# Another order for the prologue of an attention and feed-forward kernel: key stores by piece, one query half alone, split projections between single maxima

**Profile.** The page is one execution under the profiler, slowest core; times in us unless marked ns, Lnnn a source line. Parts: engine busy times, 40 slices in busy tenths (PEclk is TensorE's granted clock), DMA queues, the critical chain, the costliest instruction groups (busy, mean ns, idle before and its releaser), DMA issues. The chain is left out here.

```text
span 797.5 us, 18204 instructions
## 1 busy us (share of the span) xinstructions
PE 751.7 (94%) x7116; PEld 249.3 (31%) x7116; DVE 717.5 (90%) x878; ACT 646.8 (81%) x1189; POOL 151.2 (19%) x222
## 2 busy tenths in 40 slices
PE   7786899999999999999999999999999999999996
PEld 4533322222222222222222222222222223335554
DVE  4957899999999999999999999999999998677556
ACT  4334599999999999999999999999999998874442
POOL 5413152636100000000000000000000001234444
PEclk9779599999999999999999999999999999999998
DMA  5875302020000001000000000000000000000001
GB/s 154 273 199 126 88 23 76 22 76 23 23 23 23 22 23 38 26 23 22 23 23 22 23 23 23 23 23 23 23 23 22 23 3 2 2 1 1 28 28 53
DMA packets 22165, 33.84 MB, mean 42 GB/s; under 512 B 5760, under 2 KB 17920, under 8 KB 21504
## 3 DMA queue, kind: packets, MB, share of 16 engines
q1 hardware_dynamic: 21104, 27.44, 12.9%
q10 hardware_dynamic: 976, 5.24, 1.8%
HBM read 21.92 MB, written 9.96 MB: 40 GB/s over the span
## 5 line engine op out<-in xcount | busy, mean ns | idle before, releaser
L783 DVE TENSOR_REDUCE mx<-ps 128x1 f32<-128x1024 f32 x512 | 586.9, 1216 | 14.3 <-PE ps L1120 13.9
L654 ACT ACTIVATE prob<-ps 128x512 f32<-128x512 f32 x1024 | 556.4, 597 | 48.6 <-PE ps L1154 35.8
L1168 PE MATMUL ps<-prob,vop 128*32 128x256 f32 x4096 | 327.6, 392 | 9.9 <-ACT acc_sb L643 9.9
L1154 PE MATMUL ps<-qop,kop 51*128 51x512 bf16 x1024 | 310.3, 385 | 1.6 <-DVE attn L810 0.8
L1120 PE MATMUL ps<-kop,qop 48*128 48x512 f16 x1024 | 304.5, 390 | 4.9 <-DMA qop<-q_pieces 2.2
L1168 PEld LDWEIGHTS ps<-prob,vop 128*32 128x32 f32 x4096 | 81.1, 108 | 216.7 <-issue 108.4
L1154 PEld LDWEIGHTS ps<-qop,kop 51*128 51x128 f16 x1024 | 60.5, 94 | 213.9 <-ACT prob L654 180.9
L436 POOL TENSOR_TENSOR mpc<-mx,zeros 128x16 bf16<-128x16 f32 x32 | 7.2, 224 | 498.3 <-DVE mx L783 498.3
L1282 PE MATMUL ps<-qop,upT 128*128 128x512 f16 x256 | 59.5, 380 | 5.5 <-DVE rest L916 5.4
L1120 PEld LDWEIGHTS ps<-kop,qop 48*128 48x128 bf16 x1024 | 53.2, 94 | 15.6 <-issue 9.9
L478 POOL TENSOR_TENSOR prob<-rest,prob 128x512 f16<-128x512 f32 x24 | 28.1, 1181 | 35.4 <-ACT prob L626 35.4
(11 more groups left out here) (117 smaller groups left out, 426.2 us busy)
## 6 DMA issues: line engine op xcount, KB each, us to landing
qop<-q_pieces SPq DMA_DIRECT2D x64, 192.0 KB, 3.2
q_pieces<-pcs SPq DMA_DIRECT2D x16, 192.0 KB, 4.7
q_pieces<-upT SPq DMA_DIRECT2D x16, 192.0 KB, 3.4
xr<-in_L_attn_x SPq DMA_DIRECT2D x4, 512.0 KB, 5.7
k_pieces<-pck SPq DMA_DIRECT2D x12, 128.0 KB, 2.4
kop<-k_pieces SPq DMA_DIRECT2D x4, 384.0 KB, 4.9
out<-kop SPq DMA_DIRECT2D x3, 512.0 KB, 2.9
fraw<-in_L_ffn_W_up ACTq DMA_DIRECT2D x1, 1024.0 KB, 7.2
```

What stands on the lines that cost most here:

```text
L654: nc.scalar.activation(prob[:, t % PSLOTS, :], ps[:, 4 + slot_of(t) % 3, :], ACT.Exp, scale=SCALE).then_inc(prob_done, 1)
L783: v.tensor_reduce(mx[:, c % 2, p:p + 1], ps[:, 2 * (p % 2):2 * (p % 2) + 2, :], AX.XY, ALU.max, negate=True).then_inc(max_done, 1)
L1154: pe.matmul(ps[:, 4 + slot_of(t) % 3, :], kop[rows, b, HG * hg + j, key:key + P], qop[rows, c, j, :], start=True, stop=True).then_inc(scor ...
L1168: last = pe.matmul(ps[VW * j:VW * (j + 1), ACC, cols], vop[:, b, key_tile(t), HG * hg + j, :], prob[:, t % PSLOTS, cols], start=(group == ...
```

**Starting point.**

| | before |
|---|---|
| median of three runs | 800.16 us |
| the profiled execution | 799.39 us, span 797.5 us |
| TensorE busy | 751.7 us (94%) |
| VectorE busy | 717.5 us (90%) |
| ScalarE busy | 646.8 us (81%) |
| GpSimd busy | 151.2 us (19%) |

**Computes.**

```python
def attn(x, Wq, Wk, Wv, memory, memory_norm, memory_weight):      # x: (2, 1024, 256)
    q, k, v = x @ Wq.T, x @ Wk.T, x @ Wv.T                        # 256, 64, 64 features
    qh = q.reshape(b, s, 4, 8, 8)
    kh, vh = k.reshape(b, s, 8, 8), v.reshape(b, s, 8, 8)
    scores = jnp.einsum('bsqhd,bthd->bqhst', qh, kh) / np.sqrt(8)
    probs = jax.nn.softmax(scores, axis=-1)
    a_dot = jnp.einsum('bqhst,bthd->bsqhd', probs, vh)
    sigma_q = jax.nn.elu(q.reshape(b, s, 4, 64))
    a_mem = sigma_q @ memory / (sigma_q @ memory_norm)
    w = jax.nn.sigmoid(memory_weight)
    return a_dot * (1.0 - w) + a_mem * w

def ffn(x, W_up, W_gate, W_down):                                 # 1024 hidden
    # ternary(W): scale = mean(|W|) + 1e-8; clip(round(W / scale), -1, 1) * scale
    wu, wg, wd = ternary(W_up), ternary(W_gate), ternary(W_down)
    return (jax.nn.silu(x @ wu.T) * (x @ wg.T)) @ wd.T

x = layernorm(x + attn(x, ...))
out = layernorm(x + ffn(x, ...))
```

**Change tried.** Only the prologue changes. The key store waits for the high piece and the low piece apart and issues one DMA for each, whose source is read three times over. The first query half is stored ahead of the gathering of the keys. ScalarE waits for the first gathered queries before it issues the three weight loads. The query projections of chunk 1 move behind the first two score tiles, and the projections of chunks 1 and 2 are cut into their two matmuls, which are placed between single score tiles; the memory reads move too. VectorE, ScalarE, GpSimd and SyncE get orders to match. The PSUM banks are dealt out anew, the ELU result gets a second pair of buffers in `tneg`, and several waits change with the banks.

```diff
-PROJ = ((0, 2), (1, 2), (0, 0), (0, 1), (1, 0), (1, 1), (0, V), (1, V),
-        (2, 2), (2, 0), (2, 1), (2, V), (3, 2), (3, V), (3, 0), (3, 1))
+PROJ = ((0, 2), (0, 0), (1, 2), (0, 1), (0, V), (1, V), (1, 0), (1, 1),
+        (2, 2), (2, V), (2, 0), (2, 1), (3, 2), (3, V), (3, 0), (3, 1))
...
-        sig = [sb(f"sig{j}", [P, HALF]) for j in range(2)]
+        tneg = sb("tneg", [P, ER * DM], BF16)
+        sig_even = [sb(f"sig{j}", [P, HALF]) for j in range(2)]
+        sig_odd = [tneg[:, :].bitcast(F32)[:, HALF * j:HALF * (j + 1)] for j in range(2)]
+        sig = (sig_even, sig_odd)
...
-        BOUND_BANKS = (6, 0)
+        BOUND_BANKS, FSUM_BANK = (6, 4), 7
...
-            return (2, 4, 4, 4)[ch] + kc
+            return ((2, 3), (4, 5), (7, 4), (7, 4))[ch][kc]
-            return ((7, 4, 0, 2), (5, 6, 1, 3), (6, 7, 5, 4), (6, 7, 5, 4))[ch][j]
+            return ((7, 4, 0, 2), (5, 6, 1, 3), (5, 6, 7, 4), (5, 6, 7, 4))[ch][j]
-            return ((7, 4), (5, 6), (6, 7), (4, 5))[ch][st % 2]
+            return ((7, 4), (5, 6), (7, 4), (5, 6))[ch][st % 2]
...
-                sp.wait_ge(pk_out[hs], 16 * PIECES * (b + 1))
+                sp.wait_ge(pk_out[hs], 32 * (b + 1))
...
             def store_keys(ch):
 
-                sp.wait_ge(rest_done, split_nth(ch, 2))
-                for a in range(PIECES):
-                    sp.dma_start(kd[ch // 2, ch % 2, :, a].rearrange("r f s -> f r s"), pck[:, ch % 2, :, :]).then_inc(pk_out[ch % 2], 16)
+                for r, done in enumerate((hi_done, rest_done)):
+                    sp.wait_ge(done, split_nth(ch, 2))
+                    src = pck[:, ch % 2, r, :].unsqueeze(1).broadcast_to([DKV, PIECES, HALF])
+                    sp.dma_start(kd[ch // 2, ch % 2, r].rearrange("a f s -> f a s"), src).then_inc(pk_out[ch % 2], 16)
...
             store_keys(0)
             store_keys(1)
+            store_queries(0, 0, 0)
             load_kop(0, 0)
             load_kop(0, 1)
-            store_queries(0, 0, 0)
...
             store_keys(2)
+            load_kop(1, 0)
             for n in range(2):
                 store_queries(2, 0, n)
-            load_kop(1, 0)
+            move_max(0, 0)
...
-                if j == 0:
-                    move_max(0, 0)
...
-            def add_mem(ch):
-
-                for st in range(TPC):
-                    n = TPC * ch + st
-                    pool.wait_ge(mem_scaled, n + 1)
-                    pool.tensor_tensor(xr[:, n, :], xr[:, n, :], amem[:, n % 2, :], ALU.add).then_inc(xr_done, 1)
+            def add_mem(n):
+
+                pool.wait_ge(mem_scaled, n + 1)
+                pool.tensor_tensor(xr[:, n, :], xr[:, n, :], amem[:, n % 2, :], ALU.add).then_inc(xr_done, 1)
+
+            def low(ch, j):
+
+                pc = pieces[ch % 2][j]
+                pool.wait_ge(mid_done, 2 * ch + mid_nth(j))
+                pool.tensor_tensor(pc[:, 2, :], rest[j][:, :], pc[:, 1, :], ALU.subtract).then_inc(lo_done, 1)
...
-            for ch in range(CHUNKS):
-                for j in range(2):
-                    pool.wait_ge(mid_done, 2 * ch + mid_nth(j))
-                    pc = pieces[ch % 2][j]
-                    pool.tensor_tensor(pc[:, 2, :], rest[j][:, :], pc[:, 1, :], ALU.subtract).then_inc(lo_done, 1)
-                if ch == 1:
-                    add_mem(0)
-                    add_mem(1)
-                if ch == 2:
-                    add_mem(2)
-                    split_max(0, 0)
-                if ch == 3:
-                    add_mem(3)
+            low(0, 0)
+            low(0, 1)
+            add_mem(0)
+            add_mem(1)
+            low(1, 0)
+            add_mem(2)
+            add_mem(3)
+            low(1, 1)
+            for n in range(TPC, 2 * TPC):
+                add_mem(n)
+            split_max(0, 0)
+            low(2, 0)
+            low(2, 1)
+            low(3, 0)
+            add_mem(8)
+            add_mem(9)
+            low(3, 1)
+            for n in range(10, CHUNKS * TPC):
+                add_mem(n)
...
             copy_x(0)
             copy_x(1)
             high(0, 2)
+            high(0, 0)
             high(1, 2)
-            high(0, 0)
+            middle(0, 0)
             high(0, 1)
-            middle(0, 0)
             middle(0, 1)
             act.wait_ge(mw_in, 16)
             nc.scalar.activation(w1[:, 1:2], w1[:, 0:1], ACT.Exp, scale=-1.0).then_inc(w_step, 1)
-            high(1, 0)
             elu_exp(0)
-            high(1, 1)
-            middle(1, 0)
-            middle(1, 1)
             copy_v(0)
             copy_v(1)
-            elu_exp(1)
+            act.wait_ge(qop_in[0], 32)
             for w in range(3):
                 act.dma_start(raw_as(w, first_raw(w)), f_dram[w]).then_inc(f_in[w], 16)
+            high(1, 0)
+            middle(1, 0)
+            high(1, 1)
+            middle(1, 1)
+            elu_exp(1)
             copy_x(2)
             high(2, 2)
+            copy_v(2)
             high(2, 0)
+            sum_weight(0)
             high(2, 1)
             middle(2, 0)
+            copy_x(3)
             middle(2, 1)
-            copy_v(2)
             elu_exp(2)
-            copy_x(3)
             high(3, 2)
+            sum_weight(1)
             copy_v(3)
-            sum_weight(0)
             high(3, 0)
+            middle(3, 0)
             high(3, 1)
-            middle(3, 0)
             middle(3, 1)
             elu_exp(3)
-            sum_weight(1)
             sum_weight(2)
...
-                    v.scalar_tensor_tensor(out=sig[j][:, :], in0=elu_e[j][:, :], scalar=-1.0, in1=ps[:, proj_bank(ch, j), :],
+                    v.scalar_tensor_tensor(out=sig[ch % 2][j][:, :], in0=elu_e[j][:, :], scalar=-1.0, in1=ps[:, proj_bank(ch, j), :],
...
             take_rest(0, 2)
+            take_rest(0, 0)
             take_rest(1, 2)
-            take_rest(0, 0)
             take_rest(0, 1)
             bound_x(1)
             spread_bounds(1)
             memory_weight_sigmoid()
+            elu(0)
+            early_maxima(0, 1, 2)
+            scale_mem(0, 0)
+            early_maxima(3)
+            scale_mem(0, 1)
             take_rest(1, 0)
-            elu(0)
+            early_maxima(4)
+            scale_mem(0, 2)
+            early_maxima(5)
+            scale_mem(0, 3)
             take_rest(1, 1)
+            early_maxima(6)
             scale_keys(1)
-            for st in range(TPC):
-                scale_mem(0, st)
+            early_maxima(7)
             elu(1)
-            early_maxima(range(0, 2))
-            for st in range(TPC):
-                scale_mem(1, st)
-                early_max(2 + st)
-            early_maxima(range(6, 8))
+            early_maxima(8, 9, 10)
             take_rest(2, 2)
-            early_max(8)
+            scale_mem(1, 0)
+            early_maxima(11)
+            scale_mem(1, 1)
+            early_maxima(12)
+            scale_mem(1, 2)
+            scale_mem(1, 3)
+            early_maxima(13, 14, 15)
             take_rest(2, 0)
-            early_max(9)
+            early_maxima(16, 17)
             take_rest(2, 1)
-            early_max(10)
+            early_maxima(18)
+            copy_mt(0, 0, 2)
             elu(2)
-            early_maxima(range(11, 13))
+            early_maxima(19)
             take_rest(3, 2)
-            for st in range(TPC):
-                scale_mem(2, st)
-                early_max(13 + st)
+            early_maxima(20, 21)
             take_rest(3, 0)
-            early_max(17)
+            early_maxima(22)
+            scale_mem(2, 0)
             take_rest(3, 1)
-            early_max(18)
-            copy_mt(0, 0, 2)
-            early_max(19)
+            scale_mem(2, 1)
+            early_maxima(23)
+            scale_mem(2, 2)
+            scale_mem(2, 3)
             elu(3)
             for st in range(TPC):
-                early_max(20 + st)
                 scale_mem(3, st)
...
-                    v.tensor_scalar(wscale[:, :, 0], ps[:, MISC, 0:3], 1.0 / (DE * DM), Q_EPS, ALU.mult, ALU.add).then_inc(fscale_step, 1)
+                    v.tensor_scalar(wscale[:, :, 0], ps[:, FSUM_BANK, 0:3], 1.0 / (DE * DM), Q_EPS, ALU.mult, ALU.add).then_inc(fscale_step, 1)
...
-                if ch == 3 and st == 0:
-                    pe.wait_ge(rest_done, split_nth(ch, 2))
-                    pe.wait_ge(v_done, ch + 1)
+                if (ch, st) == (2, 0):
+                    pe.wait_ge(rest_done, split_nth(3, 2))
+                if (ch, st) == (2, 1):
+                    pe.wait_ge(v_done, 4)
...
-                if ch == 2:
-                    pe.wait_ge(mem_scaled, TPC * ch)
-                if ch == 3:
+                if (ch, kc) == (2, 0):
+                    pe.wait_ge(mem_scaled, TPC)
+                if (ch, kc) == (2, 1):
+                    pe.wait_ge(scale_step, 6)
+                if (ch, kc) == (3, 0):
                     pe.wait_ge(rest_done, split_nth(2, 2))
+                if (ch, kc) == (3, 1):
```

(120 more changed lines are left out.)

**Outcome.** New time over old: 1.0094, so slower.

The changed kernel is slower. Its median is 808.27 us (20 runs, 803.18 to 810.78) against 800.21 us before (20 runs, 798.83 to 802.97). The ratio is 1.0094, with a 95% interval of 1.0079 to 1.0109. The profiled execution took 808.01 us, with a span of 806.1 us.

The account below looks back on a forecast made before the run. In the prologue, TensorE's floor (28.8 + 46.1 + 6 = 80.9 us) exceeded VectorE's 77.3; about 3 us of hand-overs put the quads at about 84 us instead of 90, so 800.2 - 6 = 794 us, range 787.5 to 799.5.

Parts of the forecast that it names:

- The step on the first tile: Prologue: with query stores ahead of the key gathers and fewer key issues, first score tile at about 28.8 us, 2.5 earlier.
- The step on the waits: Prologue, first tile to quads: half projections between single maxima fill VectorE's holes; about 3 us added for remaining hand-overs.
- The size of the moved work: Prologue, TensorE: two projections and four memory reads, about 6 us, now come after the first tile.
- The counter case that I named: Prologue: clock stays at 1.2 GHz; added TensorE work, later projections and longer waits eat the gain: 802 us; slower 0.11.
- nothing behind the prologue answers: From the quads on: nothing gives the gain back, as the quads have their inputs by then; 800.2 - 6 = 794 us.

**Why the prediction was wrong.**

I forecast 794 us, in a range of 787.5 to 799.5 us, and gave slower a chance of 0.11. The kernel took 808.27 us against 800.21 us. I had the quads starting at about 84 us; they start at 98.07 us.

**The main cause** is that the change moves needed work out of a stretch that the transfers fill anyway. The first score tile waits until its queries have been gathered from HBM, about 31 us in either kernel. Before, the two query projections of chunk 1 and the memory reads of chunk 0 ran in that time, and TensorE waited only 2.19 us. Now it waits 7.84 us, and the moved work stands behind the tile: from the first tile to the quads TensorE is busy for 53.46 us instead of 45.37 us. With that work put back in front, the median was 2.6 us above the kernel before instead of 8.1 us, and the ratio fell from 1.0094 to 1.0011 (0.9985 to 1.0037). With that work moved behind the first two tiles of the kernel before, uncut and together with ScalarE's later weight loads, the kernel took 813.74 us against 801.06 us. Both directions point to the same cause, and the first gives it about two thirds of the loss.

**The rest of the loss** is less sure. The new stores, put into the kernel before with nothing else of the change, made it 2.3 us slower (802.81 us against 800.54 us), about as much as was left once the work was back in front. That the two add up in this way is not shown, for no run had the rest of the change without these two.

**The step on the first tile failed.** I forecast it at 28.8 us, since the query store would no longer stand behind the key gathers. It came at 30.66 us. The issue of its gather did move, from 27.34 to 23.98 us, but the gather then took 5.9 to 6.2 us to land instead of 2.8 to 3.3 us. Between 26 and 28 us the DMA engines were busy for 0.34 of the time before and for 0.96 after the change. With the new stores alone the first tile was 0.8 us later than before. I had carried the landing time of a gather on nearly idle DMA engines over to full ones. The Trainium skill, "DMA: Bandwidth & Descriptors", section "Issuing engines are not separate DMA queues", says that transfers from any issuing engine end up on the same 16 DMA engines and interleave. The trace of the kernel before agrees: the next two gathers, which SyncE issued right behind ScalarE's weight loads, took 12.3 to 12.8 us, and 6.2 to 6.4 us after the change, where the weight loads come later.

**The step on the waits failed by the most.** My sum was 28.8 us for the first tile, 52.1 us of TensorE's work and only 3 us for hand-overs, on the idea that half projections between single maxima would fill the holes. It gives 83.9 us. TensorE's first quad tile came at 89.26 us before, so even this sum stands for a gain of 5.4 us and not the 6 us that I took. Measured, the first tile is 1.9 us late, the busy time 1.4 us longer (53.46 us), and the time without work 10.95 us longer (13.95 us instead of 3), together 14.2 us. TensorE's time without work behind the first tile was 12.61 us before, so the change did not fill the holes at all. What TensorE waits for after the change are banks of PSUM that VectorE has yet to read for the memory term (5.0 us; 2.9 us before), copies of the transposed x (3.1 us; 2.0 us before), the ELU of chunk 3 (2.8 us), the turned maxima (1.3 us) and the key bounds (1.0 us). With the move alone, uncut, this time was 17.0 us, so the rest of the change, the cutting in it, gave back 3 us of what the move had brought, and no more.

**The size of the moved work was also short.** I took it as about 6 us. Ahead of the tile it takes 6.0 us, at a clock of 1.00. Behind the tile, cut in pieces, it takes 9.1 us: two of the four half projections ran at 1.2 GHz and took 2.07 and 2.08 us, where the other two took 1.13 and 1.12 us.

**The counter case that I named** had later projections and more TensorE work, and both came. Its condition, a clock that stays at 1.2 GHz, did not: the clock was back at 1.00 by 38 us, and its mean from the first tile to the quads was 0.76, against 0.74 before. I priced the case at 802 us, so even that was 6 us short. It charged the moved work against an earlier first tile that came only 0.6 us earlier.

**The clock was not the cause of the median.** In the longer wait the granted clock falls to 0.50, 1.2 GHz, and two score matmuls then take 0.61 us instead of 0.39 us. The Trainium skill, "TensorE: Matmul & The Clock Gate", section "Part 1: The HAM clock gate", calls the throttled state the default that activity releases. The trace agrees as far as the first tile: with 62 idle matmuls in the wait the clock was still 1.00 there. It then fell to 0.50 between 32 and 34 us, while needed matmuls ran without a pause behind a wait of 1.73 us. The median of this kernel was 808.30 us, ratio 1.0081 (1.0047 to 1.0116), not apart from the changed kernel. At the same mean clock of 0.969, the changed kernel took 807.89 and 808.01 us and the kernel before 799.87 to 801.60 us. But two of the ten runs with the idle matmuls took 799.72 and 800.71 us, at mean clocks of 0.984 and 0.983 that no other kernel here reached, so the clock matters in single runs. What a clock held up through the whole prologue would bring is not known.

**What I had right** is that nothing behind the prologue answers: both kernels need 708 us from the first quad tile to the end.

**What stays open.** The kernel with the work put back has a wide interval, and its runs spread from 796.39 us at a mean clock of 0.979 to 805.26 us at 0.965. Whether the cut projections bring one or two microseconds of their own can't be told from it. Another order of the last tiles, two of them between the last memory reads, gave 808.05 us, so the long look of the end is not where the time went, at least as far as that one other order shows.

**What to carry to other kernels.**

Work that fits into a wait for a transfer costs nothing there, and it costs its full time when it is moved behind the wait; so before reordering, ask whether the transfer's landing moves at all. Price a transfer that is issued earlier by the load on the DMA engines at its new time, not by its landing time at the old one. When two engines both have holes in the same stretch, list what ends each hole on the engine that is later, and forecast only the holes that the new order ends. Here I kept 3 us of some 13 us in the sum, and 14 us were measured.

**What the runs showed of the hardware.**

- The same gather of queries landed in 2.8 to 3.3 us from its issue when it went out on nearly drained DMA engines (busy share 0.34 from 26 to 28 us), and in 5.9 to 6.2 us when the key gathers were still under way (0.96). Issued right behind the weight loads, the next two gathers took 12.3 to 12.8 us.
- The 28 transposes of the identity took 3.23 us and the 62 took 6.94 us, so some 0.11 us each at full clock. I had expected 0.23 us, which I had taken from rows of transposes of other data.
- The spread between runs goes with the mean granted clock. The changed kernel took 803.18 to 805.21 us at 0.975 or 0.976 and 808.09 to 810.78 us at 0.963; with the wait filled it ranged from 799.72 us at 0.984 to 811.64 us at 0.963. The kernel before stayed between 798.83 and 802.97 us.
